# Moving the carry input's reduction behind the Q projection, and issuing two x loads earlier

## The chip, the cores and the metric

The kernel runs on all 8 cores of one Trainium2 chip. Each core works on its own 1024 tokens; no core waits for another. The metric is the device time of the slowest core, in microseconds. The profile is one execution, recorded on the slowest core (core 4 here).

## What is computed

One layer: a gated linear recurrence in place of attention, a layer norm around it, a gated feed-forward network, and a second layer norm. For x of shape (4, 2048, 2048), with 16 heads of 128 and an inner width of 8192:

```python
q = x @ Wq; v = x @ Wv                       # per head
state[t] = lam * state[t-1] + v[t]           # lam = sigmoid(beta), one per head
y = q * state
y = layernorm(y) * ln_g + ln_b
x = layernorm(x + (y * silu(x @ Wg)) @ Wo)   # without scale and bias
x = layernorm(x + (silu(x @ Wgate) * (x @ Wup)) @ Wdown)
```

Each batch row of 2048 tokens is shared by two cores. The core with the second half needs the state at the end of the first half. It gets it without talking to the other core: since the recurrence is linear, the state is (sum over t of lam^(1023-t) x[t]) @ Wv. The inner sum, "z" below, is a matrix of 16 heads by 2048, taken over the first half's tokens, the input x_car. A flag (cflag) makes it zero on cores that hold a first half; they do the same work.

## The kernel before

The program is written by hand for each engine: every block under `@blk.tensor`, `@blk.vector` and so on is appended to that engine's queue in the order of the source, and each engine works through its queue in order. Waits are on semaphores that count an engine's finished instructions (sT, sV, sS, sP) or a transfer's landing. All tensors that TensorE multiplies are bf16. Weights and x are float32 in memory and are cast by the transfer, so these loads are issued by GpSimd (the software queue, q0 in the profile). SyncE (SP) issues only the small inputs, the x loads of the second layer norm (1 MB each, float32) and the stores.

The stages, in TensorE's order:

- **x transposes (L242).** x_loc arrives in two halves of 2048 KB in bbuf (L172, L188), is transposed in 128x128 tiles and copied to tbuf by VectorE (L253).
- **decay, wpow, wredT (L262 to L328).** 16 rounds, one for each head, go from VectorE (L269, L272) to GpSimd (L279) to ScalarE (L287, L290) and back; then 8 rounds of iota on GpSimd (L302), VectorE (L312), ScalarE (L319) and VectorE (L325) make wredT, the powers of lam. TensorE has no part in it.
- **z (L342 to L399).** Eight steps, one for each 256 columns: 8 matmuls of wredT with x_car in vbuf into bank 5 (L350), then VectorE copies the 16x256 result to zsb, a part of sscr (L360). All steps use bank 5, so each waits for the copy before it. A cast (L368), two groups of 8 transposes (L384) and their copies (L394) give zT. TensorE waits for x_car and for wredT ahead of the first step (L346, L347).
- **Q (L403 to L443).** Eight panels of Wq, each 1024 KB in bf16, in two slots of warena. A panel is 4 groups of 16 matmuls of 512 columns (L424). GpSimd issues panels 0 and 1 at L340, behind the 8 iotas of its queue, and panel pi when panel pi - 2 has been used (L408). Both slots are separate from the two that Wv uses.
- **V (L449 to L505).** Eight panels of Wv. For each, 16 matmuls of zT with the panel (L465), which give the carried state, then 8 groups of 16 matmuls for v (L487), copied into vbuf, over x_car. TensorE waits for zT ahead of the first (L462).
- **Scan and gate (L555 to L679)**, the sums for the first norm (L705, L709), its statistics and their broadcast over the partitions (L759, L760, semaphore value l1bc_done).
- **y2 (L767 to L797).** 32 groups of 4 operations on VectorE. Each goes through a float32 temporary of 128x512, which is sscr[:, 0:512]:

```python
tmp = sscr[:, 0:NT]                       # L782
v.tensor_mul(tmp, ysl, p[n2][:, 0:NT])    # L783
v.tensor_add(tmp, tmp, p[2 + n2][...])    # L785
v.tensor_scalar(tmp, tmp, ln_g, ln_b)     # L787
v.tensor_mul(gsl, tmp, gsl)               # L792
```

- **Wo (L801 to L846)**, then the second norm: SyncE loads x in 8 pieces into two halves of sscr (L861). Pieces 0 and 1 wait for the end of y2 (L858), since the temporary is in sscr; piece ci waits for VectorE's use of piece ci - 2 (L860). VectorE adds each to the result (L872).
- **FFN (L1008 to L1171)**, 64 pairs of gate and up groups and the down products, and the last norm with its stores.

x_car is issued by GpSimd at L193, behind a wait for the second half of x (L192) and ahead of all of GpSimd's work for decay. It is 4096 KB in bf16. sqscr is a bf16 buffer of 128x2048 that holds the squares for the sums (L693, read by L709) and the squares of the second and third norm.

Of the kernel before, what the change touches and what calls it, by code (L numbers as in the profile page):

```python
# [7 lines left out]
F32 = mybir.dt.float32  # L8
# [30 lines left out]
def build_program(c: Cfg):  # L39
# [72 lines left out]
    def tick(inst, e, k=1):  # L112
        inst.then_inc(semmap[e], k)
        cnt[e] += k
        return cnt[e]
# [6 lines left out]
    def dtick(inst, name):  # L122
        ds[name][1] += 16
        inst.then_inc(ds[name][0], 16)
        return (name, ds[name][1])

    def dwait(eng_obj, key):
        name, v = key
        eng_obj.wait_ge(ds[name][0], v)
# [4 lines left out]
    def wtb(eng_obj, idx):  # L134
        if idx in bank_r:
            e, n = bank_r[idx]
            eng_obj.wait_ge(semmap[e], n)
# [23 lines left out]
    @blk.sync  # L161
    def _(sy):
        dtick(sy.dma_start(llrow[:1, :H], beta16), "small")
        dtick(sy.dma_start(llrow[:1, H:H + 1], cflag), "small")
        dtick(sy.dma_start(lngb[:, 0:KT], lng_col), "small")
        mil["small_in"] = dtick(sy.dma_start(lngb[:, KT:2 * KT], lnb_col),
                                "small")

    @blk.gpsimd
    def _(g):  # L170
        h2 = NCH // 2
        mil["x_bf0"] = dtick(g.dma_start(  # L172
            AP(bbuf, 0, [[KT * TOK, 128], [D, h2], [1, D]]),
            AP(x_loc.tensor, 0, [[D, 128], [128 * D, h2], [1, D]])), "xh0")
        g.iota(tscr[:, 0:128], [[1, 128]], base=0, channel_multiplier=-1,
               allow_small_or_imprecise_dtypes=True)
        g.iota(tscr[:, 128:256], [[1, 128]], base=1, channel_multiplier=0,
               allow_small_or_imprecise_dtypes=True)
        g.memset(ident[:, :], 1.0)
        g.memset(epsc[:, :], 1e-5)  # L180
        g.memset(ones_r[:1, :], 1.0)
        mil["iotas"] = tick(g.memset(onesb_c[:, :], 1.0), "P")
        g.wait_ge(sP, mil["iotas"])
        mil["ident"] = tick(g.affine_select(
            ident[:, :], ident[:, :], [[1, 128]], ALU.is_equal, 0.0,
            base=0, channel_multiplier=-1), "P")
        dwait(g, mil["x_bf0"])
        mil["x_bf"] = dtick(g.dma_start(  # L188
            AP(bbuf, h2 * D, [[KT * TOK, 128], [D, NCH - h2], [1, D]]),
            AP(x_loc.tensor, h2 * 128 * D,  # L190
               [[D, 128], [128 * D, NCH - h2], [1, D]])), "xh1")
        dwait(g, mil["x_bf"])  # L192
        mil["x_car"] = dtick(g.dma_start(  # L193
            AP(vbuf, 0, [[NCH * D, 128], [D, NCH], [1, D]]),
            AP(x_car.tensor, 0, [[D, 128], [128 * D, NCH], [1, D]])), "x")

    @blk.scalar
    def _(sc):
# [137 lines left out]

    @blk.gpsimd
    def _(g):
        for pi in range(min(2, NPAN)):
            mil[("wqp", pi)] = panel_dma(g, "q", pi, pi % 2)  # L340

    for n in range(D // PW):  # L342
        @blk.tensor
# [53 lines left out]
    mil["zT_done"] = cnt["V"]  # L397
    bank_r[7] = ("V", mil["zT_done"])
    bank_r[6] = ("V", mil["zT_done"])  # L399

    qgrp = 0
    NDT = PW // 128
    for pi in range(NPAN):  # L403
        slot = pi % 2
        if pi >= 2:
            @blk.gpsimd
            def _(g, pi=pi, slot=slot):
                g.wait_ge(sT, mil[("qpdone", pi - 2)])  # L408
                mil[("wqp", pi)] = panel_dma(g, "q", pi, slot)
        for dtl in range(NDT):  # L410
            dt = pi * NDT + dtl
            for n2 in range(NN2):
                bk = qgrp % 4

                @blk.tensor
                def _(t, pi=pi, slot=slot, dt=dt, dtl=dtl, n2=n2, bk=bk,
                      qgrp=qgrp):
                    if dtl == 0 and n2 == 0:
                        dwait(t, mil[("wqp", pi)])
                        if pi == 0:  # L420
                            t.wait_ge(sV, mil["xT_done"])
                    wtb(t, bk)
                    for k in range(KT):
                        inst = t.matmul(  # L424
                            p[bk][:, 0:NT],
                            warena[:, slot * WSL + k * PW + dtl * 128:
                                   slot * WSL + k * PW + (dtl + 1) * 128],
                            tbuf[:, k * TOK + n2 * NT: k * TOK + (n2 + 1) * NT],
                            start=(k == 0), stop=(k == KT - 1))
                    mil[("qmm", qgrp)] = tick(inst, "T")  # L430
                    bank_w[bk] = ("T", cnt["T"])
                    if dtl == NDT - 1 and n2 == NN2 - 1:
                        mil[("qpdone", pi)] = cnt["T"]

                @blk.vector
                def _(v, dt=dt, n2=n2, bk=bk, qgrp=qgrp):
                    v.wait_ge(sT, mil[("qmm", qgrp)])
                    tick(v.tensor_copy(
                        qbuf[:, dt * TOK + n2 * NT: dt * TOK + (n2 + 1) * NT],
                        p[bk][:, 0:NT]), "V")  # L440
                    mil[("qev", qgrp)] = cnt["V"]
                    bank_r[bk] = ("V", cnt["V"])
                qgrp += 1  # L443
    mil["q_done"] = cnt["V"]
    if c.stop == "Q":
        return dbg_finish()

    vgrp = 0
    for pi in range(NPAN):  # L449
# [318 lines left out]
    for n2 in range(NN2):  # L768
        for pi in range(NPAN):
            for dtl in range(NDT):  # L770
                dt = pi * NDT + dtl
                ggrp = pi * NDT * NN2 + dtl * NN2 + n2

                @blk.vector
                def _(v, dt=dt, n2=n2, ggrp=ggrp):
                    if first_y2[0]:
                        first_y2[0] = False
                        v.wait_ge(sT, mil["l1bc_done"])
                    v.wait_ge(sS, mil[("gsil", ggrp)])
                    v.wait_ge(sV, cnt["V"])  # L780
                    ysl = qbuf[:, dt * TOK + n2 * NT: dt * TOK + (n2 + 1) * NT]
                    tmp = sscr[:, 0:NT]  # L782
                    tick(v.tensor_mul(tmp, ysl, p[n2][:, 0:NT]), "V")  # L783
                    v.wait_ge(sV, cnt["V"])
                    tick(v.tensor_add(tmp, tmp, p[2 + n2][:, 0:NT]), "V")  # L785
                    v.wait_ge(sV, cnt["V"])
                    tick(v.tensor_scalar(tmp, tmp, lngb[:, dt:dt + 1],  # L787
                                         lngb[:, KT + dt:KT + dt + 1],
                                         ALU.mult, ALU.add), "V")
                    v.wait_ge(sV, cnt["V"])  # L790
                    gsl = bbuf[:, dt * TOK + n2 * NT: dt * TOK + (n2 + 1) * NT]
                    inst = v.tensor_mul(gsl, tmp, gsl)  # L792
                    mil[("y2", ggrp)] = tick(inst, "V")
                if n2 == NN2 - 1:
                    mil[("y2dt", dt)] = cnt["V"]
        mil[("y2h", n2)] = cnt["V"]
# [54 lines left out]
    for ci in range(NCH):  # L851
        xsl = (ci % 2) * D
        mc = ci * 8

        @blk.sync
        def _(sy, ci=ci, xsl=xsl):
            if ci < 2:
                sy.wait_ge(sV, mil["y2_done"])  # L858
            else:
                sy.wait_ge(sV, mil[("l2res", ci - 2)])  # L860
            mil[("xld", ci)] = dtick(sy.dma_start(  # L861
                AP(sscr, xsl, [[SFREE, 128], [1, D]]),
                AP(x_loc.tensor, ci * 128 * D, [[D, 128], [1, D]])),
                "xld%d" % (ci % 2))

        @blk.vector
        def _(v, ci=ci, xsl=xsl, mc=mc):
            dwait(v, mil[("xld", ci)])
            if ci == 0:
                v.wait_ge(sV, mil["attn_done"])  # L870
            rsl = qbuf[:, ci * D:(ci + 1) * D]
            inst = v.scalar_tensor_tensor(rsl, rsl, 1.0, sscr[:, xsl:xsl + D],  # L872
                                          ALU.mult, ALU.add,
                                          accum_out=mscr[:, mc:mc + 1])
            mil[("l2res", ci)] = tick(inst, "V")

        @blk.vector
        def _(v, ci=ci, mc=mc):
            v.wait_ge(sV, cnt["V"])
            rsl = qbuf[:, ci * D:(ci + 1) * D]  # L880
            inst = v.scalar_tensor_tensor(sqscr[:, 0:D], rsl, 1.0, rsl,
                                          ALU.mult, ALU.mult,
                                          accum_out=mscr[:, mc + 1:mc + 2])
            mil[("l2sq", ci)] = tick(inst, "V")
# [433 lines left out]
```

## Time and profile before

| | us |
|---|---|
| median of 2 runs | 2363.17 |
| lowest and highest | 2359.66, 2366.68 |
| profiled execution | 2362.57 |
| its span, slowest core | 2361.0 |
| spans of the 8 cores | 2335.0 to 2361.0 |

| engine | busy us | share of the span |
|---|---|---|
| TensorE, matmuls (PE) | 1915.7 | 81% |
| VectorE (DVE) | 581.1 | 25% |
| ScalarE (ACT) | 373.7 | 16% |
| GpSimd (POOL) | 220.3 | 9% |

In the profile, L12 is line 12 of the kernel before, and "out<-in" names what an instruction writes and reads. Times of rows in order of time count from the start of the span. "[62.81 <-DVE wredT L325]" behind a row is how long the engine was idle before it and what ended that. PEld is TensorE's loading of weights, which overlaps its matmuls. The granted clock is a share of full speed (2.4 GHz). The time from the issue of a transfer to its landing is given in us.

### The profile page before, as it was taken

How to read it: one execution, taken by the hardware profiler on the slowest of the kernel's cores; microseconds unless marked ns; L12 is line 12 of the kernel's file. 1: busy time of each engine (PE TensorE's matmuls, PEld its weight loads, DVE VectorE, ACT ScalarE, POOL GpSimd, SP SyncE). 2: the span in 40 equal slices, each digit the busy share in tenths (PEclk: the TensorE clock that was granted, in tenths of full speed). 3: DMA queues.
4: the chain of work that ended last, by engine and by line, in shares of the span. 5: the costliest groups of instructions: out<-in, count | busy, mean ns of one | idle time of the engine just before them, and what ended most of it. 6: DMA issues, size and time to landing. Idle time of an engine off the chain costs nothing.

```text
span 2361.0 us, 25535 instructions; the slowest of 8 cores (2335.0 to 2361.0 us)
## 1 busy us (share of the span) xinstructions
PE 1915.7 (81%) x9898; PEld 962.8 (41%) x9898; DVE 581.1 (25%) x1351; ACT 373.7 (16%) x424; POOL 220.3 (9%) x230
## 2 busy tenths in 40 slices
PE   2199999962299029999999999999999999997550
PEld 2044885421266024444444444444444444443220
DVE  3121224467611640100111111111111111111154
ACT  1500003520000022222121121112112111200002
POOL 0100000000000001111111111111111111100000
PEclk9999999985699559999999999999999999999775
DMA  8347464520152706989787697687768768732403
GB/s 122 42 60 97 51 78 54 72 36 0 36 72 38 142 1 56 79 80 94 67 83 77 55 94 78 74 76 79 78 59 92 79 71 81 76 49 36 61 10 142
DMA packets 368325, 161.04 MB, mean 68 GB/s; under 512 B 265812, under 2 KB 364116, under 8 KB 366164
## 3 DMA queue, kind: packets, MB, share of 16 engines
q0 software_dynamic: 365616, 142.62, 56.5%
q1 hardware_dynamic: 2596, 16.79, 1.8%
q8 instruction: 85, 1.39, 0.2%
q14 instruction: 28, 0.23, 0.0%
HBM read 293.62 MB, written 8.39 MB: 128 GB/s over the span
## 4 chain that ended last, share of the span: by engine, by line
PE 78%; DVE 9%; DMA 7%; issue 3%; ACT 2%; POOL 0%; DVEq 0%; ACTq 0%; POOLq 0%; SPq 0%
PE p L1128 19%; PE p L1034 18%; PE p L1065 18%; PE p L827 6%; PE p L487 5%; PE p L424 5%; PE p L585 5%; DMA warena<-wd_t 2%; DMA warena<-wgu_t 2%; DMA bbuf<-x_loc 1%; DMA sscr<-x_loc 1%; DVE sscr L783 1%; DVE sscr L785 1%; DVE bbuf L792 1%; DVE sscr L787 1%
## 5 line engine op out<-in xcount | busy, mean ns | idle before, releaser
L1034 PE MATMUL p<-tbuf,warena 128*128 128x512 bf16 x2048 | 466.0, 381 | 6.8 <-DMA warena<-wgu_t 5.1
L1065 PE MATMUL p<-tbuf,warena 128*128 128x512 bf16 x2048 | 464.5, 380 | 5.6 <-DMA warena<-wgu_t 5.6
L1052 ACT ACT_TABLE_LOAD x128 | 164.2, 1283 | 1023.2 <-PE p L1034 1023.2
L1034 PEld LDWEIGHTS p<-tbuf,warena 128*128 128x128 bf16 x2048 | 201.0, 98 | 251.2 <-issue 12.2
L1065 PEld LDWEIGHTS p<-tbuf,warena 128*128 128x128 bf16 x2048 | 200.6, 98 | 248.8 <-issue 8.3
L1128 PE MATMUL p<-warena,vbuf 128*128 128x512 bf16 x1024 | 232.0, 390 | 39.5 <-DMA warena<-wd_t 38.4
L991 POOL DMA_DIRECT2D warena<-wgu_t x128 | 146.2, 1148 | 879.4 <-PE p L1065 845.1
L1128 PE MATMUL p<-warena,qbuf 128*128 128x512 bf16 x1024 | 222.3, 379 | 0.0
L827 PE MATMUL p<-warena,bbuf 128*128 128x256 bf16 x1024 | 146.3, 277 | 87.9 <-DVE bbuf L792 43.6
L1144 DVE TENSOR_TENSOR bbuf<-bbuf,p 128x512 bf16<-128x512 bf16 x128 | 88.0, 688 | 402.9 <-PE p L1128 402.9
L1128 PEld LDWEIGHTS p<-warena,vbuf 128*128 128x128 bf16 x1024 | 101.7, 100 | 169.1 <-issue 54.5
L827 PEld LDWEIGHTS p<-warena,bbuf 128*128 128x128 bf16 x1024 | 100.2, 98 | 135.3 <-issue 97.6
L1128 PEld LDWEIGHTS p<-warena,qbuf 128*128 128x128 bf16 x1024 | 100.2, 98 | 120.8
L1085 DVE TENSOR_TENSOR vbuf<-sscr,p 128x512 bf16<-128x512 f32 x64 | 44.0, 688 | 412.2 <-PE p L1065 412.2
L1085 DVE TENSOR_TENSOR qbuf<-sscr,p 128x512 bf16<-128x512 f32 x64 | 44.0, 688 | 401.8 <-PE p L1065 401.8
L585 PE MATMUL p<-tbuf,warena 128*128 128x512 bf16 x512 | 114.0, 381 | 0.0
L487 PE MATMUL p<-warena,tbuf 128*128 128x256 bf16 x1024 | 113.2, 273 | 0.0
L424 PE MATMUL p<-tbuf,warena 128*128 128x512 bf16 x512 | 112.4, 383 | 0.0
L487 PEld LDWEIGHTS p<-warena,tbuf 128*128 128x128 bf16 x1024 | 99.5, 98 | 13.2 <-issue 1.7
L601 ACT ACT_TABLE_LOAD x32 | 41.1, 1283 | 323.0 <-PE p L585 323.0
L955 PE MATMUL ptr<-ident,bbuf 128*128 128x128 bf16 x64 | 8.1, 307 | 96.0 <-DVE bbuf L930 96.0
L1052 ACT ACTIVATE sscr<-p 128x512 f32<-128x512 f32 x128 | 76.4, 597 | 1.4
(125 smaller groups left out, 841.3 us busy)
## 6 DMA issues: line engine op xcount, KB each, us to landing
warena<-wgu_t POOLq DMA_DIRECT2D x128, 512.0 KB, 11.7
warena<-wd_t POOLq DMA_DIRECT2D x32, 1024.0 KB, 14.6
warena<-wq POOLq DMA_DIRECT2D x8, 1024.0 KB, 10.9
warena<-wv POOLq DMA_DIRECT2D x8, 1024.0 KB, 10.2
warena<-wg POOLq DMA_DIRECT2D x8, 1024.0 KB, 10.5
warena<-wo POOLq DMA_DIRECT2D x8, 1024.0 KB, 10.3
sscr<-x_loc SPq DMA_DIRECT2D x8, 1024.0 KB, 9.9
out_loc<-sscr SPq DMA_DIRECT2D x8, 1024.0 KB, 4.2
```

Of the source, the lines that this page charges most:

```text
L424: inst = t.matmul(p[bk][:, 0:NT], warena[:, slot * WSL + k * PW + dtl * 128: slot * WSL + k * PW + (dtl + 1) * 128], tbuf[:, k * TOK + n2 ...
L487: inst = t.matmul(p[bk][:, 0:PW], tbuf[:, k * TOK + ci * 128: k * TOK + (ci + 1) * 128], warena[:, slot * WSL + k * PW: slot * WSL + (k + ...
L585: inst = t.matmul(p[bk][:, 0:NT], warena[:, slot * WSL + k * PW + dtl * 128: slot * WSL + k * PW + (dtl + 1) * 128], tbuf[:, k * TOK + n2 ...
L601: inst = sc.activation(bbuf[:, dt * TOK + n2 * NT: dt * TOK + (n2 + 1) * NT], p[bk][:, 0:NT], AF.Silu)
L827: inst = t.matmul(p[bk][:, 0:PW], bbuf[:, k * TOK + ci * 128: k * TOK + (ci + 1) * 128], warena[:, slot * WSL + k * PW: slot * WSL + (k + ...
L991: return dtick(g.dma_start(AP(warena, slot * GUSL, [[WARENA, 128], [OPW, KT], [1, OPW]]), AP(wgu_t.tensor, col0, [[2 * INTER, 128], [128 * ...
L1034: inst = t.matmul(p[gbk][:, 0:NT], warena[:, (j % 2) * GUSL + k * OPW + ot * 128: (j % 2) * GUSL + k * OPW + (ot + 1) * 128], tbuf[:, k * ...
L1052: inst = sc.activation(sscr[:, SIL_OFF + (gg % 2) * NT: SIL_OFF + (gg % 2 + 1) * NT], p[gbk][:, 0:NT], AF.Silu)
L1065: inst = t.matmul(p[ubk][:, 0:NT], warena[:, (2 + j % 2) * GUSL + k * OPW + ot * 128: (2 + j % 2) * GUSL + k * OPW + (ot + 1) * 128], tbuf ...
L1085: inst = v.tensor_mul(buf[:, off + ot * TOK + n2 * NT: off + ot * TOK + (n2 + 1) * NT], sscr[:, SIL_OFF + (gg % 2) * NT: SIL_OFF + (gg % 2 ...
L1128: inst = t.matmul(p[bk][:, 0:512], buf[:, off + ot * TOK + ci * 128: off + ot * TOK + (ci + 1) * 128], warena[:, WD_OFF + sub * WDSL + klo ...
L1144: inst = v.tensor_add(asl, asl, p[bk][:, 0:512])
```

## The change

Two independent edits.

First, on GpSimd the wait for x_bf and the load of x_car move from the head of its queue to a place behind the issue of Wq panels 0 and 1; and the whole z block, on TensorE and on VectorE, moves from ahead of Q to behind Q, ahead of V. Its instructions are the same. The waits of the z block for x_car, for wredT and for zbf move with it.

Second, the temporary of y2 moves from sscr to sqscr (seen as float32), and x loads 0 and 1 of the second norm wait for the broadcast matmuls ahead of y2 in place of the end of y2.

```diff
@@ -189,10 +189,7 @@
             AP(x_loc.tensor, h2 * 128 * D,
                [[D, 128], [128 * D, NCH - h2], [1, D]])), "xh1")
-        dwait(g, mil["x_bf"])
-        mil["x_car"] = dtick(g.dma_start(
-            AP(vbuf, 0, [[NCH * D, 128], [D, NCH], [1, D]]),
-            AP(x_car.tensor, 0, [[D, 128], [128 * D, NCH], [1, D]])), "x")
+
@@ -336,67 +333,12 @@
     @blk.gpsimd
     def _(g):
+        dwait(g, mil["x_bf"])
         for pi in range(min(2, NPAN)):
             mil[("wqp", pi)] = panel_dma(g, "q", pi, pi % 2)
-
-    for n in range(D // PW):
-        @blk.tensor
-        def _(t, n=n):
-            if n == 0:
-                dwait(t, mil["x_car"])
-                t.wait_ge(sV, mil["wred_done"])
...
-    mil["zT_done"] = cnt["V"]
-    bank_r[7] = ("V", mil["zT_done"])
-    bank_r[6] = ("V", mil["zT_done"])
+        mil["x_car"] = dtick(g.dma_start(
+            AP(vbuf, 0, [[NCH * D, 128], [D, NCH], [1, D]]),
+            AP(x_car.tensor, 0, [[D, 128], [128 * D, NCH], [1, D]])), "x")
 
     qgrp = 0
     NDT = PW // 128
@@ -444,6 +386,65 @@
     mil["q_done"] = cnt["V"]
     if c.stop == "Q":
         return dbg_finish()
+
+    for n in range(D // PW):
+        @blk.tensor
+        def _(t, n=n):
+            if n == 0:
+                dwait(t, mil["x_car"])
+                t.wait_ge(sV, mil["wred_done"])
+            wtb(t, 5)
...
+    mil["zT_done"] = cnt["V"]
+    bank_r[7] = ("V", mil["zT_done"])
+    bank_r[6] = ("V", mil["zT_done"])
@@ -779,7 +780,7 @@
                     v.wait_ge(sS, mil[("gsil", ggrp)])
                     v.wait_ge(sV, cnt["V"])
                     ysl = qbuf[:, dt * TOK + n2 * NT: dt * TOK + (n2 + 1) * NT]
-                    tmp = sscr[:, 0:NT]
+                    tmp = sqscr[:, 0:2 * NT].bitcast(F32)
                     tick(v.tensor_mul(tmp, ysl, p[n2][:, 0:NT]), "V")
@@ -855,7 +856,7 @@
             if ci < 2:
-                sy.wait_ge(sV, mil["y2_done"])
+                sy.wait_ge(sT, mil["l1bc_done"])
             else:
```

## Rows read from the trace of the kernel before

**Rows 1.** The page: software DMA queue (packets, MB, share); chain that ended last, by engine

```profile
q0 software_dynamic: 365616, 142.62, 56.5%
...
PE 78%; DVE 9%; DMA 7%; issue 3%; ACT 2%; POOL 0%; DVEq 0%; ACTq 0%; POOLq 0%; SPq 0%
```

**Rows 2.** Busy us of each engine in a stretch, granted clock, DMA share, GB/s

```profile
50.00:100.00 50.00, 0.00 (x0) 0.00 (x0) 8.70 (x37) 32.87 (x53) 5.05 (x20) 1.00 0.31 54
```

**Rows 3.** Timeline (start, us, what), landing of x_car, chain in time

```profile
37.11 0.89 POOL L193 DMA_DIRECT2D vbuf<-x_car  x1 [16.09 <-DMA bbuf<-x_loc]
...
108.90 1.86 PE L350 MATMUL p<-vbuf,wredT 128*16 128x256 bf16 x8 [62.81 <-DVE wredT L325]
120.40 1.03 PE L350 MATMUL p<-vbuf,wredT 128*16 128x256 bf16 x8 [0.66 <-DVE sscr L360]
125.46 1.21 DVE L368 CAST sscr<-sscr 16x2048 bf16<-16x2048 f32 x1
127.86 0.67 DVE L394 COPY zT<-p 128x16 bf16<-128x16 bf16 x8
...
vbuf<-x_car POOLq DMA_DIRECT2D x1, 4096.0 KB, 29.3
...
127.36 112.30 PE p L424 x512
...
239.66 1.84 PE p L465 x16
```

**Rows 4.** Timeline and landing (min/median/max) of the first two wq panels

```profile
105.30 2.33 POOL L332 DMA_DIRECT2D warena<-wq  x2 [0.32 <-issue]
...
DMA to landing us min/median/max: 13.2/15.3/17.3
```

**Rows 5.** Granted clock in a stretch; timeline of TensorE around a gap

```profile
128.00:130.00 2.00, 2.00 (x6) 0.76 (x5) 0.52 (x8) 0.00 (x0) 0.00 (x0) 0.50 0.04 8
...
1114.39 5.22 PE L1065 MATMUL p<-tbuf,warena 128*128 128x512 bf16 x16 [5.62 <-DMA warena<-wgu_t]
1119.45 3.62 PE L1034 MATMUL p<-tbuf,warena 128*128 128x512 bf16 x16
1122.90 3.62 PE L1065 MATMUL p<-tbuf,warena 128*128 128x512 bf16 x16
```

**Rows 6.** Panel issues and landings: three in a row, then one alone at 143.5

```profile
212.92 1.14 POOL L332 DMA_DIRECT2D warena<-wq  x1 [12.88 <-PE p L424]
214.05 2.29 POOL L332 DMA_DIRECT2D warena<-wv  x2
...
DMA to landing us min/median/max: 12.0/15.4/18.8
DMA to landing us min/median/max: 18.8/21.0/23.2
...
DMA to landing us min/median/max: 10.2/10.2/10.2
```

**Rows 7.** FFN: issue of wd_t, wait for the wgu_t behind it, median landing

```profile
1094.32 1.78 POOL L1000 DMA_DIRECT2D warena<-wd_t  x2
...
1106.04 24.68 DMA warena<-wgu_t
...
warena<-wgu_t POOLq DMA_DIRECT2D x128, 512.0 KB, 11.7
```

**Rows 8.** DMA busy tenths in 40 slices of 104 to 128 and 36 to 70

```profile
DMA  0000000579999999999999999999997200000000
...
DMA  0000179999999989899999899999989999300000
```

**Rows 9.** Loads 0 and 1 of x, their reader L872, the first y2 operation L783

```profile
DMA to landing us min/median/max: 5.2/6.2/7.3
...
L872 DVE SCALAR_TENSOR_TENSOR qbuf<-qbuf,sscr x8: 2285/2286/2292, 770.9 to 820.3; 128x2048 bf16<-128x2048 bf16 x8
...
L783 DVE TENSOR_TENSOR sscr<-qbuf,p x32: 687/687/689, 536.3 to 630.7; 128x512 f32<-128x512 bf16 x32
```

More of the change, by code:

```diff
@@ L338, in _ @@
     def _(g):
+        dwait(g, mil["x_bf"])
         for pi in range(min(2, NPAN)):
             mil[("wqp", pi)] = panel_dma(g, "q", pi, pi % 2)
+        mil["x_car"] = dtick(g.dma_start(
+            AP(vbuf, 0, [[NCH * D, 128], [D, NCH], [1, D]]),
+            AP(x_car.tensor, 0, [[D, 128], [128 * D, NCH], [1, D]])), "x")
+    qgrp = 0
+    NDT = PW // 128
+    for pi in range(NPAN):
+        slot = pi % 2
+        if pi >= 2:
+            @blk.gpsimd
+            def _(g, pi=pi, slot=slot):
+                g.wait_ge(sT, mil[("qpdone", pi - 2)])
+                mil[("wqp", pi)] = panel_dma(g, "q", pi, slot)
+        for dtl in range(NDT):
+            dt = pi * NDT + dtl
+            for n2 in range(NN2):
+                bk = qgrp % 4
+                @blk.tensor
+                def _(t, pi=pi, slot=slot, dt=dt, dtl=dtl, n2=n2, bk=bk,
+                      qgrp=qgrp):
+                    if dtl == 0 and n2 == 0:
+                        dwait(t, mil[("wqp", pi)])
+                        if pi == 0:
+                            t.wait_ge(sV, mil["xT_done"])
+                    wtb(t, bk)
+                    for k in range(KT):
+                        inst = t.matmul(
+                            p[bk][:, 0:NT],
+                            warena[:, slot * WSL + k * PW + dtl * 128:
+                                   slot * WSL + k * PW + (dtl + 1) * 128],
+                            tbuf[:, k * TOK + n2 * NT: k * TOK + (n2 + 1) * NT],
+                            start=(k == 0), stop=(k == KT - 1))
+                    mil[("qmm", qgrp)] = tick(inst, "T")
+                    bank_w[bk] = ("T", cnt["T"])
+                    if dtl == NDT - 1 and n2 == NN2 - 1:
+                        mil[("qpdone", pi)] = cnt["T"]
+                @blk.vector
+                def _(v, dt=dt, n2=n2, bk=bk, qgrp=qgrp):
+                    v.wait_ge(sT, mil[("qmm", qgrp)])
+                    tick(v.tensor_copy(
+                        qbuf[:, dt * TOK + n2 * NT: dt * TOK + (n2 + 1) * NT],
+                        p[bk][:, 0:NT]), "V")
+                    mil[("qev", qgrp)] = cnt["V"]
+                    bank_r[bk] = ("V", cnt["V"])
+                qgrp += 1
+    mil["q_done"] = cnt["V"]
+    if c.stop == "Q":
+        return dbg_finish()
     for n in range(D // PW):
@@ L399, in build_program @@
     bank_r[6] = ("V", mil["zT_done"])
[L401 to L413, printed above, removed]
-                @blk.tensor
[L416 to L446, printed above, removed]
     vgrp = 0
```

## Prediction

> **What bounds the kernel now.** I read the page first, then the busy time by stage, then the order of time in the stages that the change touches, and last the landings of the transfers. On the page the chain that ended last runs through TensorE for 78% of the span [rows 1]; the stages show where it does not: from 50 to 100 us TensorE does nothing, while ScalarE is busy for 32.9 of the 50 [rows 2]. From 127.36 on the chain lies on TensorE without a break, all 512 matmuls of Q in one piece of 112.30 us and V behind them [rows 3]. The reader is to see two things in these rows: at the front of the kernel another engine sets the time, and once Q has begun, what is added on TensorE's queue before V is added to the end.
>
> The order of time in the front shows what the idle stretch ends on. The carry input (x_car) is issued at 37.11 us and lands 29.3 us later, at 66.4, but the first z matmul (L350) starts at 108.90, released by VectorE's wredT (L325) after 62.8 us of waiting [rows 3]. So x_car has 42.5 us of slack today, and the decay and wredT chain on VectorE, ScalarE and GpSimd sets the start. The same chain also holds back the Q weights: GpSimd issues the first two wq panels at 105.30 and 106.48, after its last iota (L302). They land after 13.2 and 17.3 us, at 118.5 and 123.8 [rows 4]. The z block runs from 108.90 to 127.36, 18.5 us, and about half of it (108.9 to 118.5) lies under the landing of the first panel, which Q would have waited for anyway. Q then takes its 112.30 us and the V stage starts at 239.66 [rows 3].
>
> **Change, part 1: Q before z.** I follow the start of V, since all behind it keeps its order.
>
> (a) Start of Q. GpSimd's wait for x_bf is over long before its new place, and the wq issues stay behind the same iota, so they stay at 105.3. Panel 0 is needed at once: 118.5, plus 0.2 for the wait to end, an estimate (125.46 + 1.21 for the cast, the two transpose groups and their hand-overs all fit into 1.9 us [rows 3]). 118.7 - 127.36 = -8.7 us.
>
> (b) Clock. Q now starts on a TensorE that has been idle since the transposes. A dense start after little work costs: the granted clock is 0.50, that is 1.2 GHz, from 128 to 130 us, when Q has just begun. Q took 112.30 us where 512 matmuls at the steady 3.45 us per 16 (1119.45 to 1122.90) make 110.4 [rows 5], so its slow start cost 1.9 us. I take +1.9 for the cold start; the ramp of today moves to V, which now comes behind the gappy z block, and cancels.
>
> (c) Panel 2. x_car is now issued third, at about 107.6, behind two panels. What counts is who comes next in the queue: panel 2 is issued when panel 0 is used up, 118.7 + 13.8 + 1.9 = 134.4, and all of these are in the one software queue (q0) of the page [rows 1]. Three panels issued back to back at 212.92, 214.05 and 215.21 land after 12.0, 18.8 and 23.2 us, at 224.9, 232.9 and 238.4: one behind the other, 5.5 to 8 us apart, where a panel that has the queue to itself lands after 10.2 [rows 6]. In the FFN a wgu_t load issued at 1106.04, behind two wd_t loads issued 11 to 12 us earlier, lands after 24.7 us against a median of 11.7 [rows 7]. So the queue serves in order of issue. In the transfer shares cut into 40 slices the two panels' traffic fills 108.2 to about 122.6, 3 us behind their issue and 1 us before the last landing; x_car's fills 40.0 to 65.2, 25.2 us [rows 8]. Behind the panels x_car runs from 122.6 to 147.8 and lands near 149. Panel 2 adds 7.2 us (two panels in 14.4), and the landing 1: it lands at 156.0. The Trainium skill ("DMA: Bandwidth & Descriptors", Queues, rings and completion order) says that each DMA engine consumes one ring's descriptors in ring order; by that rule panel 2 waits for all of x_car, as here; if two transfers instead shared the engines, the sum would be the rival's below.
>
> TensorE needs panel 2 at 118.7 + 2 x 13.8 + 1.9 = 148.2 and gets it at 156.2, 0.2 after landing: +8.0 us. After a gap the clock is low again: the group behind the 5.6 us gap, at 1114.39, was 5.22 us busy against 3.62 for the next one, so +1.6 [rows 5]. Panel 3 is issued near 148.4, queues behind panel 2 and lands near 163 (one 7.2 us step later), before 156.2 + 1.6 + 13.8 = 171.6. From there a panel is issued 13.8 us ahead and needs 10 to 12: hidden as today.
>
> (d) z behind Q. Nothing covers it now. Once warm, a z step is eight matmuls and the copy that the next step waits for, since all use one bank. Three steps fill 120.40 to 125.46, 1.7 us each, so 8 x 1.7 = 13.6; from the last copy through the cast and the transposes is 125.46 to 127.36 = 1.9; and V, unlike Q today, waits for the second copy of zT too (127.86 + 0.67), 1.3 more [rows 3]. Together +16.8 us. x_car has landed by then, and the first wv panels, issued behind the last wq panel, have over 25 us for the 23.2 that such a pair took.
>
> Sum: -8.7 + 1.9 + 8.0 + 1.6 + 16.8 = **+19.6 us**. V starts near 259.3.
>
> **Change, part 2: x loads of the second layer norm.** Loads 0 and 1 are issued behind the broadcast matmuls (about 536 us, where L783 begins) in place of the end of y2, whose last group begins at 630.7. They land after 7.3 us at most, by about 641, and their first reader starts at 770.9 [rows 9]. They are hidden by some 130 us today; earlier issue gains nothing. Loads 2 and later still wait for l2res of ci - 2, so what this stage waits for them stays. Load 0 sits on SP's queue alone, with nothing behind it but its own kind. What could be lost is VectorE's speed while a load lands, and the temporary's new home in sqscr. L872 took 2285 to 2292 ns in all eight cases, some with a load under way; L783 is 687 to 689 ns in all 32 [rows 9], and the new temporary has the same type and size. I take 0 for both; the spread of 2 ns over the 4 x 32 operations bounds each side at 0.3 us.
>
> **Total.** The profiled execution was 2362.57 us (span 2361.0), 0.6 under the median 2363.17. 2362.6 + 19.6 = **2382.2 us**, +0.8%. A measurement of this kernel can tell about 2%, 47 us, from no change, so this is "same" by that bound though it is a loss by its mechanism.
>
> **Rivals.**
> - The queue shares (22%). If panel 2 moves beside x_car instead of behind it, from 134.4 + 3 = 137.4, it takes twice 7.2 us and lands near 152.8: the stall is 4.8, the sum +16.4; if it is not late at all, (c) falls out and -8.7 + 1.9 + 16.8 = +10.0, 2372.6. For it: panel 0 lands after 13.2 us with one behind it and 10.2 alone, so the overlap isn't nil. Against it: the landings of [rows 6, 7]. The Trainium skill's fit for one transfer on this path ("DMA: Bandwidth & Descriptors", Anatomy of one DMA), 2.0 us plus bytes over 436 GB/s, would give x_car's 4.19 MB 11.6 us and so no stall, this rival's lower end; x_car's 29.3 us contradicts it.
> - z or x_car dearer (8%). The first z step of today has its eight matmuls in 1.86 us, where the one at 120.40 has 1.03 [rows 3]. If the gaps between z's steps let the clock fall, all eight cost 0.83 more: +6.6. If x_car's 25.2 us grow by the share by which a panel's landing varies in [rows 6] (10.2 to 12.0, 18%), that is 4.5 more. Both: 2393.3.
> - Not slower (4%). Only part 2 can pay: if sqscr as the temporary made each of the 128 operations on it quicker by 19.6 / 128 = 0.15 us, the y2 stage would give back all of part 1. It decides from 0.15 us out of 0.69; L783's spread of 2 ns speaks against it. Time: 2362.
> - Slower by over 2% (4%): x_car and panel 2, now beside the other cores' panels, take 28 us more than today, that is x_car at double its time. Time: 2410. The first panel of a row stays within 10.2 to 13.2 us [rows 4, 6], so it is unlikely.
>
> **Chances.** Forecast 62%, sharing 22%, dearer 8%, not slower 4%, over 2% slower 4%. The range takes the first three: from 2371 (no stall and half of the panel's 3 us by which it lands later with one behind it) to 2394. The forecast's own range is 2377 to 2388. Faster by over 2% would need a gain of 47 us, and no case has one; 1% is left for it out of the fourth case. Within 2%: 95%. Slower: 4%.
>
> **What would show it.** Right: first L424 matmul near 118.7, not 127.4; a gap of about 8 us on TensorE near 148, released by warena<-wq; x_car landing near 149 with panel 2 after 156; z steps of 1.7 us from about 240; V from about 259. Loads 0 and 1 on SP near 536, and every later stage unchanged but shifted by some 20 us. Wrong: no gap at 148 (the queue does not serve in order), z steps of 2.5 us (the clock fell), or a y2 group that is not 3.05 us, today's (630.7 - 536.3) / 31.

## The result, and the profile after

| | before | changed |
|---|---|---|
| median us | 2365.41 (12 runs) | 2382.70 (13 runs) |
| profiled execution us, its span | 2362.57, 2361.0 (core 4) | 2388.16, 2386.6 (core 0) |
| mean of the eight cores' spans in the profile | 2352.9 | 2374.6 |

The ratio is 1.0074 with a 95% interval of 1.0054 to 1.0094, that is 17.5 us slower (12.8 to 22.2). A second measurement of the changed kernel, in the last group of runs, gave 1.0079 (1.0061 to 1.0097), 18.7 us. The ratios leave disturbed executions out (a few per kernel had one die, or both, at a lower clock), so they are not ratios of the medians.

The page's chain that ended last, by engine, has moved a little from TensorE to the transfers (before in [rows 1]):

```profile
PE 74%; DMA 10%; DVE 9%; issue 3%; ACT 2%; POOL 0%; DVEq 0%; ACTq 0%; POOLq 0%; SPq 0%
```

The order of time in GpSimd's queue of the changed kernel (lines are those of its own source: L329 issues the wq panels, L339 x_car), and then the time to landing of panel 0, of x_car and of panel 2, min/median/max of one transfer each:

```profile
106.47 2.34 POOL L329 DMA_DIRECT2D warena<-wq  x2 [0.38 <-issue]
108.79 0.90 POOL L339 DMA_DIRECT2D vbuf<-x_car  x1
135.62 1.15 POOL L329 DMA_DIRECT2D warena<-wq  x1 [25.93 <-PE p L366]
149.43 1.14 POOL L329 DMA_DIRECT2D warena<-wq  x1 [12.67 <-PE p L366]
...
DMA to landing us min/median/max: 12.9/12.9/12.9
...
DMA to landing us min/median/max: 44.8/44.8/44.8
...
DMA to landing us min/median/max: 23.9/23.9/23.9
```

Panel 0 lands at 106.47 + 12.9 = 119.4. x_car, issued third, needs 44.8 us in place of the 29.3 of [rows 3], and lands at 153.6. Panel 2, issued at 135.62, needs 23.9 and lands at 159.5, behind x_car. A panel alone took 10.2 [rows 6].

What TensorE makes of it. The first three rows are pieces of the chain in order of time (the landing of panel 0, the first matmuls of Q, the landing of panel 2), the others the order of time on TensorE (L366 Q, L398 z, L432 the transposes of zT, L466 the first matmuls of the V stage; [rows 3] has those 16 in 1.84 us):

```profile
106.47 12.86 DMA warena<-wq
119.95 12.11 PE p L366 x49
...
135.62 23.95 DMA warena<-wq
...
159.81 6.36 PE L366 MATMUL p<-tbuf,warena 128*128 128x512 bf16 x20 [10.93 <-DMA warena<-wq]
...
244.67 1.04 PE L398 MATMUL p<-vbuf,wredT 128*16 128x256 bf16 x8
246.38 1.03 PE L398 MATMUL p<-vbuf,wredT 128*16 128x256 bf16 x8 [0.66 <-DVE sscr L408]
...
256.56 1.03 PE L398 MATMUL p<-vbuf,wredT 128*16 128x256 bf16 x8 [0.67 <-DVE sscr L408]
259.58 0.35 PE L432 MATMUL ptr<-ident,sscr 16*128 16x16 bf16 x8 [1.98 <-DVE sscr L416]
...
261.55 3.57 PE L466 MATMUL p<-warena,zT 128*16 128x256 bf16 x16 [1.40 <-DVE zT L442]
```

Q begins at 119.95 ([rows 3]: 127.36), stands still for 10.93 us up to 159.81, z's steps are 1.70 us each (244.67 to 256.56 is seven of them), and V begins at 261.55 (239.66). The next rows give busy time and, third from the end, the granted clock of three stretches: it falls in the gap and is at 0.50, 1.2 GHz, when Q resumes and when V begins.

```profile
150.00:159.00 9.00, 0.00 (x0) 0.00 (x0) 0.00 (x0) 0.00 (x0) 0.57 (x1) 0.69 1.30 166
160.00:162.00 2.00, 2.00 (x6) 0.69 (x5) 0.00 (x0) 0.00 (x0) 0.00 (x0) 0.50 1.02 139
262.00:264.00 2.00, 2.00 (x11) 1.25 (x10) 0.00 (x0) 0.00 (x0) 0.00 (x0) 0.50 0.00 0
```

The second edit. SP issues the x loads 0 and 1 at 559.67, ahead of y2; then their landing, the first operation of y2 (L784) and the reader of the loads (L873):

```profile
559.67 281.64 SPq L862 DMA_DIRECT2D sscr<-x_loc  x8
...
DMA to landing us min/median/max: 4.8/5.8/6.9
...
L784 DVE TENSOR_TENSOR sqscr<-qbuf,p x32: 686/687/689, 559.8 to 654.2; 128x512 f32<-128x512 bf16 x32
...
L873 DVE SCALAR_TENSOR_TENSOR qbuf<-qbuf,sscr x8: 2286/2286/2293, 794.4 to 847.8; 128x2048 bf16<-128x2048 bf16 x8
```

Against [rows 9] nothing has changed but the name of the temporary: 687 ns is 687 ns, and 2286 ns is 2286 ns.

One core is one sample, so here are the means over all eight cores, from the first and last instruction of each line on each core. They are my own sums over the by-line view of the eight cores. "Q, first to last" is the start of the first to the start of the last matmul. The V stage and what follows are measured from start to start.

| mean of 8 cores, us | before | changed | difference |
|---|---|---|---|
| start of Q | 125.8 | 116.6 | -9.2 |
| Q, first to last | 112.9 | 125.9 | +13.0 |
| end of Q to start of V | 0.3 | 17.2 | +16.9 |
| start of V | 239.0 | 259.7 | +20.7 |
| V stage | 132.3 | 134.0 | +1.7 |
| gate and scan to start of Wo | 167.5 | 167.4 | -0.1 |
| start of Wo to start of FFN | 344.3 | 343.6 | -0.7 |
| FFN | 1383.4 | 1383.7 | +0.3 |

The changed kernel loses 22.4 us by the end of the V stage (20.7 + 1.7), and nothing behind it moves by as much as 1 us on the mean. The profiled execution is the longest of the ten that the ratio uses (2378.14 to 2388.16), so the 21.7 us between the two profiles' mean spans are more than the 17.5 of the ratio; why not all of the 22.4 us shows in the time is taken up at the end.

### The profile page after: what moved, and what is told of

Read it like the earlier page. It is cut to its first block, busy times and chain, and to the rows that moved or that the text cites. A ratio compares the mean times of both kernels' runs of the same rounds, so it can differ in the third digit from the quotient of the medians.

```text
span 2386.6 us, 25388 instructions; the slowest of 8 cores (2363.3 to 2386.6 us)
## 1 busy us (share of the span) xinstructions
PE 1906.7 (80%) x9751; PEld 962.1 (40%) x9898; DVE 580.9 (24%) x1351; ACT 373.7 (16%) x424; POOL 220.6 (9%) x230
## 3 DMA queue, kind: packets, MB, share of 16 engines
HBM read 293.62 MB, written 8.39 MB: 127 GB/s over the span
## 4 chain that ended last, share of the span: by engine, by line
PE 74%; DMA 10%; DVE 9%; issue 3%; ACT 2%; POOL 0%; DVEq 0%; ACTq 0%; POOLq 0%; SPq 0%
PE p L1129 18%; PE p L1066 17%; PE p L1035 17%; PE p L828 6%; PE p L488 5%; PE p L586 5%; PE p L366 4%; DMA warena<-wgu_t 3%; DMA warena<-wd_t 2%; DMA warena<-wq 2%; DMA bbuf<-x_loc 1%; DMA sscr<-x_loc 1%; DVE sqscr L786 1%; DVE sqscr L784 1%; DVE bbuf L793 1%
## 5 line engine op out<-in xcount | busy, mean ns | idle before, releaser
L1066 PEld LDWEIGHTS p<-tbuf,warena 128*128 128x128 bf16 x2048 | 200.8, 98 | 258.2 <-issue 18.7
L1035 PEld LDWEIGHTS p<-tbuf,warena 128*128 128x128 bf16 x2048 | 201.0, 98 | 249.7 <-issue 11.3
L366 PE MATMUL p<-tbuf,warena 128*128 128x512 bf16 x501 | 113.3, 387 | 84.6 <-DMA warena<-wq 84.1
L828 PEld LDWEIGHTS p<-warena,bbuf 128*128 128x128 bf16 x1024 | 100.4, 98 | 135.1 <-issue 96.7
L366 PEld LDWEIGHTS p<-tbuf,warena 128*128 128x128 bf16 x512 | 50.8, 99 | 146.9 <-issue 89.0
```

The lines of the kernel that those rows point to most:

```text
L366: inst = t.matmul(p[bk][:, 0:NT], warena[:, slot * WSL + k * PW + dtl * 128: slot * WSL + k * PW + (dtl + 1) * 128], tbuf[:, k * TOK + n2 ...
L828: inst = t.matmul(p[bk][:, 0:PW], bbuf[:, k * TOK + ci * 128: k * TOK + (ci + 1) * 128], warena[:, slot * WSL + k * PW: slot * WSL + (k + ...
L1035: inst = t.matmul(p[gbk][:, 0:NT], warena[:, (j % 2) * GUSL + k * OPW + ot * 128: (j % 2) * GUSL + k * OPW + (ot + 1) * 128], tbuf[:, k * ...
L1066: inst = t.matmul(p[ubk][:, 0:NT], warena[:, (2 + j % 2) * GUSL + k * OPW + ot * 128: (2 + j % 2) * GUSL + k * OPW + (ot + 1) * 128], tbuf ...
```

## The experiments

My theory: the loss is wholly in the first edit, and it has two parts, z without cover (16.8 us) and panel 2 waiting in the software queue behind x_car (8 to 11 us), against 9 us won at the start of Q. Rivals: that the queue shares, that panels are late for another reason than x_car's place, and that the second edit has a part in it.

### Each edit alone

Only the first edit (the temporary and the x loads as in the kernel before):

```diff
-                    tmp = sqscr[:, 0:2 * NT].bitcast(F32)
+                    tmp = sscr[:, 0:NT]
...
-                sy.wait_ge(sT, mil["l1bc_done"])
+                sy.wait_ge(sV, mil["y2_done"])
```

> Only the first edit: z and x_car behind Q; the temporary of y2 and the x loads as in the kernel before. My theory (the whole loss is the first edit) expects the same as the changed kernel: V starts about 155.6 us after GpSimd's last iota against 134.8 in the kernel before, a gap of 8 to 12 us on TensorE inside Q ended by warena<-wq, and a time 15 to 21 us over before. The rival (the early x loads or the new temporary cost or save something) expects it to differ from the changed kernel's +17 us by more than 4 us.

Measured: ratio 1.0076 (1.0040 to 1.0112), 18.0 us over before; V starts 157.0 us after the last iota on the mean of the cores (before 135.1, changed 155.6). The order of time on TensorE has the gap of the changed kernel:

```profile
163.48 6.82 PE L366 MATMUL p<-tbuf,warena 128*128 128x512 bf16 x20 [11.33 <-DMA warena<-wq]
```

Only the second edit, the same two lines the other way round on the kernel before:

> Only the second edit: the temporary of y2 in sqscr, x loads 0 and 1 behind the broadcast matmuls; z ahead of Q. My theory: nothing moves, ratio 0.999 to 1.001, a y2 group stays 3.05 us and the reader L872 still starts directly behind the last Wo copy. The rival (loads land beside y2 and slow VectorE, or the temporary is cheaper) expects y2 groups other than 3.05 us and a time more than 3 us off.

Measured: ratio 0.9992 (0.9947 to 1.0037). The first y2 operation and the reader of the loads:

```profile
L783 DVE TENSOR_TENSOR sqscr<-qbuf,p x32: 686/687/689, 537.2 to 631.6; 128x512 f32<-128x512 bf16 x32
...
L872 DVE SCALAR_TENSOR_TENSOR qbuf<-qbuf,sscr x8: 2285/2289/2293, 771.7 to 822.3; 128x2048 bf16<-128x2048 bf16 x8
```

(631.6 - 537.2) / 31 = 3.05 us for a y2 group, as before. So the first edit carries the whole loss (18.0 us, the changed kernel 17.5 to 18.7), and the second none that its rows show; the ratio alone would allow -12.6 to +8.8 us. The mean of the eight cores' spans scatters less than the slowest core. Over the executions that the ratio uses it is 2355.1 us here and 2355.2 in the kernel before, and 2376.0 with the first edit alone.

This run also shows how far one profile can be trusted. Ahead of V it has the same instructions as the kernel before, yet its V starts 137.3 us after the last iota on the mean of the cores, 2.2 us more; waits of 1.1 to 2.6 us for a panel of Wq late in Q, on three cores, are a part of it. A difference of 2 us between the starts of V in two profiles shows nothing.

### x_car back at its old place

```diff
                [[D, 128], [128 * D, NCH - h2], [1, D]])), "xh1")
+        dwait(g, mil["x_bf"])
+        mil["x_car"] = dtick(g.dma_start(
+            AP(vbuf, 0, [[NCH * D, 128], [D, NCH], [1, D]]),
+            AP(x_car.tensor, 0, [[D, 128], [128 * D, NCH], [1, D]])), "x")
...
             mil[("wqp", pi)] = panel_dma(g, "q", pi, pi % 2)
-        mil["x_car"] = dtick(g.dma_start(
-            AP(vbuf, 0, [[NCH * D, 128], [D, NCH], [1, D]]),
-            AP(x_car.tensor, 0, [[D, 128], [128 * D, NCH], [1, D]])), "x")
```

> The changed kernel with the load of x_car back at its old place at the head of GpSimd's queue (37 us); z stays behind Q. My theory (panel 2 waits behind x_car in the one software queue): the gap inside Q is gone, panel 2 lands 10 to 12 us after its issue, V starts about 145 us after the last iota (134.8 - 8.7 + 1.9 + 16.8), and the time is 8 to 11 us over before. A rival (panels are late because the first two are used up 9 us sooner, or because transfers are slower beside a busy TensorE) expects a gap of some 8 to 11 us to stay and the time to stay 17 to 20 over before.

Measured: 1.0007 (0.9978 to 1.0035), +1.7 us. I measured it again, next to the changed kernel:

> z behind Q with x_car early, again with more rounds. Its trace has V 7.3 us later and the V stage 1.6 us longer; the first timing had +1.7 us with an interval of -5 to +8. If all of the front's loss reaches the end, it is 7 to 9 us over before, ratio 1.003 to 1.004; if later stages swallow some of it, under 4 us.

> The changed kernel again, to be compared on one chip with the two below. Its V starts 20.5 us later than before on the mean of the cores and its V stage is 1.7 us longer; I expect 17 to 22 us over before, ratio 1.007 to 1.0095.

Measured: 1.0014 (1.0002 to 1.0027), +3.3 us (0.5 to 6.4); the changed kernel beside it 1.0079. TensorE's waits for wq in Q, in the first and in the second run of this kernel (us in total, times, longest):

```profile
PE p L367 <- DMA warena<-wq: 72.8, 1, 72.8
...
PE p L367 <- DMA warena<-wq: 72.7, 2, 72.2
```

The wait is the one ahead of panel 0, and a second of 0.5 us in one of them; the gap of 10.9 us is gone. V starts 142.4 and 141.8 us after the last iota, where I expected 145; panels 2 and 3 land 9.2 to 10.4 us after their issue on every core. So the place of x_car in the queue made the gap, and this is not a matter of the panels being used sooner. Moving x_car alone gives back 15.4 of the 18.7 us. The rest of the miss, +3.3 in place of 8 to 11, is taken up below.

### x_car twice

A second transfer of the same size, into bbuf, which is free there, between panel 1 and x_car. Nobody uses it. (Not shown: ScalarE waits for it before it first writes into bbuf, in the gate stage.)

```diff
+        g.wait_ge(sT, mil[("xtr", ngr - 1)])
+        mil["x_dup"] = dtick(g.dma_start(
+            AP(bbuf, 0, [[KT * TOK, 128], [D, NCH], [1, D]]),
+            AP(x_car.tensor, 0, [[D, 128], [128 * D, NCH], [1, D]])), "xdup")
         mil["x_car"] = dtick(g.dma_start(
```

> The changed kernel with a second transfer of x_car's size, to bbuf (free by then), issued between wq panel 1 and x_car. It does work that nobody uses. Order theory: panel 2 waits for both, so the gap inside Q grows from 10.9 by one more x_car (25.2 us of traffic) to about 36 us, and the time is about 43 us over before. The rival (transfers in the queue share the engines) expects panel 2 to take at most three times 7.2 us from 137, a gap of no more than 15 us and a time of at most 25 us over before.

GpSimd's queue on core 0, and the first matmuls of panel 2 on the slowest core:

```profile
106.75 2.34 POOL L329 DMA_DIRECT2D warena<-wq  x2 [0.37 <-issue]
109.07 0.90 POOL L340 DMA_DIRECT2D bbuf<-x_car  x1
109.94 0.90 POOL L343 DMA_DIRECT2D vbuf<-x_car  x1
...
187.75 12.61 PE L370 MATMUL p<-tbuf,warena 128*128 128x512 bf16 x44 [36.00 <-DMA warena<-wq]
```

The gap is 36.0 us. Over the cores V starts 182.3 us after the last iota, 26.7 more than in the changed kernel, against 25.2 us of traffic of one x_car. Only two executions count, too few for a ratio; the faster is 2408.04 us against 2361.22 for the fastest of before, 47 over, and on the mean of the eight cores' spans it is 42.6 us (expected about 43). On the eight cores the gaps are 35.2 to 38.2 us, in the changed kernel 10.0 to 12.4. Sharing would have let panel 2 through after 15 us at most. Length ahead in the queue comes out one for one in the gap: this settles that the queue serves in order.

### x_car in four pieces

One piece of 1024 KB behind panels 1, 2, 3 and 4 each. The helper replaces the one load of x_car behind panel 1, and is called again behind the issue of each later panel until the pieces are used up:

```diff
+    def car_piece(g, np=4):
...
+        mil["x_car"] = dtick(g.dma_start(
+            AP(vbuf, k * q * D, [[NCH * D, 128], [D, q], [1, D]]),
+            AP(x_car.tensor, k * q * 128 * D,
+               [[D, 128], [128 * D, q], [1, D]])), "x")
...
                 mil[("wqp", pi)] = panel_dma(g, "q", pi, slot)
+                car_piece(g)
```

> The changed kernel with x_car cut into four transfers of 1024 KB, one behind wq panels 1, 2, 3 and 4 each, so that no panel has more than one piece ahead of it. Order theory: a panel and a piece are 7.2 + 6.3 us of traffic, inside the 13.8 us that a panel is used, so panel 2 lands before it is needed or at most 3 us late; V starts 142 to 146 us after the last iota (the mean of the eight cores is 142.4 with x_car early, 155.6 in the changed kernel). Rival (any x_car traffic beside Q slows the panels): the gap stays 8 us or more.

```profile
136.10 1.18 POOL L329 DMA_DIRECT2D warena<-wq  x1 [27.05 <-PE p L378]
137.27 0.72 POOL L342 DMA_DIRECT2D vbuf<-x_car  x1
149.92 1.17 POOL L329 DMA_DIRECT2D warena<-wq  x1 [11.93 <-PE p L378]
151.08 0.72 POOL L342 DMA_DIRECT2D vbuf<-x_car  x1
...
PE p L378 <- DMA warena<-wq: 73.6, 1, 73.6
```

One wait for wq on this core, the one ahead of panel 0, and no second one of more than 0.6 us on any other. V starts 142.4 us after the last iota, ratio 1.0022 (0.9971 to 1.0073). By the start of V, x_car beside Q costs nothing as long as no panel stands behind more than one piece. The same bytes in one transfer cost a gap of 11 us and 13 us of Q.

### z on two banks

On the kernel with x_car early, z's steps alternate between banks 5 and 4.

```diff
-                inst = t.matmul(p[5][0:H, 0:PW],
+                inst = t.matmul(p[5 - n % 2][0:H, 0:PW],
...
-                               p[5][0:H, 0:PW]), "V")
+                               p[5 - n % 2][0:H, 0:PW]), "V")
```

> The kernel with x_car early and z behind Q, with z's steps alternating between banks 5 and 4, so that a step doesn't wait for the copy before it. If the 16.8 us of z are eight times (matmuls and copy in a row), the seven waits of 0.66 us and more go: z's matmuls span about 8 us in place of 12.7 and V starts 4 to 5 us sooner than with one bank. Rival (VectorE's copies or a falling clock set the step): less than 2 us.

```profile
232.34 7.15 PE L399 MATMUL p<-vbuf,wredT 128*16 128x256 bf16 x64
241.48 0.34 PE L433 MATMUL ptr<-ident,sscr 16*128 16x16 bf16 x8 [1.98 <-DVE sscr L417]
```

All 64 z matmuls are now one piece of 7.15 us; in the changed kernel they span 244.67 to 257.6. V starts 136.0 us after the last iota, 6.4 (or 5.8 against the second run) less than with one bank. I had expected 4 to 5. Of these, 5.8 us lie between the end of Q and the start of V (17.2 with one bank, 11.4 here, on the mean). Ratio 0.9981 (0.9948 to 1.0015): about where before is, so two banks pay for what is left of the move.

### Q from the start

The front is bound by the chain of decay and wredT, which Q doesn't need. Here the wq panels are issued when x has landed, x_car goes in four pieces, and the 24 rounds of that chain are emitted one behind each copy of a Q group:

```diff
...
+    rounds = [(decay_round, h) for h in range(H)] + \
+             [(wred_round, st) for st in range(NCH)]
...
                 qgrp += 1
+                if rounds:
+                    f, a = rounds.pop(0)
+                    f(a)
```

> A version meant to beat both: Q starts right behind the transposes of x. The wq panels 0 and 1 are issued when x has landed (37 us), x_car follows in four pieces behind panels 1 to 4, and the 16 decay rounds and 8 wredT rounds are woven into VectorE's, ScalarE's and GpSimd's queues, one behind each copy of a Q group; z stays behind Q. If the front is bound by that chain alone, Q starts at 48 to 52 us, takes 112 to 116, and V starts at about 180 in place of 239: 55 to 60 us under before, ratio 0.974 to 0.978. A rival (the rounds take longer than the 3.45 us of a Q group and hold back its copies, so TensorE waits for banks) expects Q to take 25 us more or longer, ratio 0.985 to 0.99.

Measured: 0.9711 (0.9570 to 0.9852), about 68 us under before, more than the 55 to 60 that I expected; the interval is wide because only two executions count, and by itself it leaves open whether the gain is 2%. With two banks for z besides:

> The version with Q from the start, and z's steps alternating between two banks. Expected 4 to 5 us under the one with one bank, V at about 175; a time of 2302 to 2310 us where before stands at 2363 to 2369.

> Q from the start and two banks for z, again with more rounds. Its trace has V 65 us sooner than before; I expect 62 to 72 us under before, ratio 0.970 to 0.974.

Measured: 0.9685 (0.9588 to 0.9781), at 2289 to 2294 us where I expected 2302 to 2310, and the second time 0.9710 (0.9695 to 0.9725): 2293.0 us, 68.6 under before. V starts at 173.7 us on the mean of the cores in the first profile, where I expected 175, so what the first expectation lacked does not lie ahead of V. In the second trace, GpSimd's first issues, the start of Q, two copies of Q groups on VectorE with a round's two operations between them, and three pieces of the chain (the landing of panel 3, which held TensorE for 1.90 us, z, V):

```profile
38.12 2.29 POOL L261 DMA_DIRECT2D warena<-wq  x2 [17.14 <-DMA bbuf<-x_loc]
40.40 0.72 POOL L274 DMA_DIRECT2D vbuf<-x_car  x1
...
51.96 28.27 PE L378 MATMUL p<-tbuf,warena 128*128 128x512 bf16 x123 [4.85 <-DMA warena<-wq]
...
60.05 0.69 DVE L392 CAST qbuf<-p 128x512 bf16<-128x512 f32 x1 [2.37 <-PE p L378]
60.99 0.29 DVE L293 TENSOR_SCALAR sscr<-tscr,llbc 128x128 f32<-128x128 f32 x1 [0.24 <-DVE qbuf L392]
61.19 0.28 DVE L296 TENSOR_SCALAR sscr<-tscr,llbc 128x128 f32<-128x128 f32 x1
63.51 0.69 DVE L392 CAST qbuf<-p 128x512 bf16<-128x512 f32 x1 [2.04 <-PE p L378]
...
82.69 13.88 DMA warena<-wq
...
168.14 7.16 PE p L417 x64
...
179.22 2.35 PE p L485 x16
```

Q starts at 51.96. A round's two operations (L293, L296) sit between two copies of Q groups (L392), which still follow each other every 3.46 us, the pace of TensorE. Q takes 113.7 us on the mean of the cores (112.9 before), so the rival, in which the rounds hold back its copies, is out. V starts at 179.22, on the mean of the cores at 174.3 against 239.0. What is left are waits of 4.7 to 6.0 us for panel 0 on four of the cores, and of at most 1.9 us at a time inside Q.

## Why the prediction was right, point by point

The predicted time was 2382.2 us, and the changed kernel's median is 2382.7. That the total is nearer than its parts is luck: a term that did not belong into the sum (b) stood in for most of what another was short of (c), and the median of the kernel before, over more runs, is 2.8 us above the 2362.6 that the prediction added to. What was right is the mechanism of (a), (c) and (d). By the ratio the loss is 17.5 to 18.7 us, against +19.6.

- **(a) Start of Q, -8.7.** Measured -9.2 on the mean. x_car's issue behind the two panels did not delay panel 0: 12.9 us on the slowest core, 13.2 before.
- **(b) Cold start, +1.9.** The size is right, the place is wrong. With x_car early Q takes 112.6 us from first to last matmul, before 112.9: Q paid for a slow start in both. What is new is a slow start of the V stage, 1.7 us, at 1.2 GHz from 262 to 264. I had written that today's ramp "moves to V ... and cancels" and added one for Q: one is right, but it falls behind the start of V, so it did not belong into a sum that ends there. The 145 us that I expected for x_car early had the same 1.9 in it; without it they are 143, measured 142.4 and 141.8.
- **(c) Panel 2, +8.0 and +1.6.** The mechanism stands, on the evidence of three runs (early, twice, in pieces). The size was too small: the gap is 10.9 us on the slowest core, and panel 2 lands 23.9 us after its issue, where I had 21.6. x_car landed at 153.6, not 149; 1.2 us of that is this core's later start (106.47 in place of 105.30), and most of the rest is panel 1: with x_car behind it, it lands 20.2 us after its issue, at 127.8, where it took 17.3 with nothing behind it [rows 4]. x_car follows 25.8 us later. On all eight cores panel 1 lands after 16.9 to 21.2 us, before after 14.8 to 18.3. Q is 13.0 us longer. I had 11.5, of which 1.9 is the term of (b), so the panel was short by 3.4: 9.6 expected, 13.0 measured. The gap is 11.0 us on the mean of the cores (8.0 expected), and the slow matmuls behind it cost 2.0 (1.6 expected): 20 of them take 6.36 us, at 0.216 us each they would take 4.3.
- **(d) z behind Q, +16.8.** Measured +16.9. The steps are 1.70 us, so the clock did not fall inside z, and the "dearer" rival falls. In the kernel before it was z that ran on the low clock, for its first three steps and a part of the fourth: they are 2.53 us apart there. These two rows are its second and its fifth step:

```profile
111.43 1.87 PE L350 MATMUL p<-vbuf,wredT 128*16 128x256 bf16 x8 [0.67 <-DVE sscr L360]
...
118.70 1.03 PE L350 MATMUL p<-vbuf,wredT 128*16 128x256 bf16 x8 [0.67 <-DVE sscr L360]
```

The granted clock in that profile is 1.00 from 108 to 116 us all the same. Here the spacing of equal matmuls tells the level, and the granted clock does not.
- **Part 2, 0.** Nothing in its rows, and nothing in its time beyond the interval.
- **The end, +19.6.** By the start of V 20.7, by the end of the V stage 22.4, but the time shows 17.5 to 18.7. I had taken it that all that is added ahead of V is added to the end. For the kernel with x_car early it is plainer: 6.7 us later at V, 8.3 with the V stage (its second profile), and 3.3 in the time. Two things make up a part of this. One is the metric: over the executions that the ratios use, the mean of the eight cores' spans is 20.2 us over before in the changed kernel (second measurement) and 5.4 with x_car early, so more of the loss arrives than the slowest core shows. The other is the single profile of before, as the second edit alone shows. Against that run, in the same group, the V stage ends 22.2 us later with the first edit alone, 7.1 with x_car early and 47.4 with x_car twice; the mean spans are 20.9, 3.9 and 42.7 longer. What is left are 1 to 5 us. Of the stages behind V the FFN differs most between the profiles: with x_car early (second profile) it takes 1377.7 us from start to start of the last matmul, before 1383.4, and there TensorE waits less for weights. In before, slowest core:

```profile
PE p L1128 <- DMA warena<-wd_t: 38.4, 6, 11.8
PE p L1065 <- DMA warena<-wgu_t: 5.6, 1, 5.6
```

In the kernel with x_car early, second run, slowest core (the lines are shifted by two):

```profile
PE p L1130 <- DMA warena<-wd_t: 31.1, 6, 9.1
PE p L1067 <- DMA warena<-wgu_t: 7.4, 1, 7.4
```

Summed over both, the mean of the cores is 42.5 us before and 37.9 here; 45.6 with the second edit alone; 43.1 and 38.8 in the two profiles of the changed kernel; and 38.2 to 40.5 in seven other profiles of kernels with Q ahead of z. The waits with z ahead of Q are mostly some 2 to 5 us longer. This is a correlation between two profiles of the one kind and ten of the other, and a weak one: two cores make up the 45.6 (52.2 and 65.2 us, the other six 41.3 on the mean), and the changed kernel's own first profile has 43.1. Whether the order of z and Q has a part in it, and how, is not shown.

The rival of the sharing queue is out by the doubled x_car, and so is the Trainium skill's fit for one transfer ("DMA: Bandwidth & Descriptors", Anatomy of one DMA) as a price here: it gives x_car 11.6 us by its 4.19 MB, or, an estimate by the 8.39 MB that it reads as float32, 21.2; the trace has 29.3 alone and 44.8 behind two panels. The same page of the Trainium skill says that on each DMA engine descriptors are consumed in ring order (Queues, rings and completion order; the sentence stands there in the paragraph on the queues of SP and ACT). The landings in GpSimd's queue agree with it: panel 2 lands 23.9 us after its issue behind one x_car, and 48.2 to 51.2 behind two.

## What to carry to other kernels

A load that is not urgent, put into a queue ahead of one that is, holds it back by all of its length that is still to run, even if both are "prefetched": count what stands in front of the next urgent load, and cut the patient one into pieces that fit between. Moving small, serial work (z) off the head of TensorE's queue only pays if it was alone there: half of it lay under a weight load, and behind Q it lay under nothing. And when an engine idles at the start, ask which work does not need the chain that it waits for; here that was Q, and letting it go first, with the chain woven in behind it (and x_car in pieces, and two banks for z), was worth 68.6 us where the change as made lost 17.5.

## What the runs showed of the hardware that I had not expected

In all thirteen profiles the two cores of a pair (0 and 1, 2 and 3, and so on) do not run alike. One of them is some 2 us ahead from its load of x on, and gets the first wq panel some 4 us sooner after its issue than the other. Which of the two it is changes from profile to profile: cores 0, 2, 5 and 6 in the kernel before, cores 1, 2, 4 and 7 in the changed one. In the kernel before, core 6 and core 7, landing of the first two panels (min/median/max):

```profile
DMA to landing us min/median/max: 9.4/12.1/14.8
```

```profile
DMA to landing us min/median/max: 13.2/15.2/17.3
```

9.4 us and 13.2 us for panel 0, with the first iota chain of core 6 also 2.4 us ahead. All four pairs show it (9.4 to 10.0 against 13.2 to 14.2). In kernels with Q ahead of z this distance goes into the start of Q: 113.4 against 119.6 in the changed kernel, cores 2 and 3. In twelve of the thirteen profiles the slowest core is a late one of its pair, so the start of Q read on an early core would be about 6 us off. It also bears on the prediction's argument for the rival of sharing, panel 0 after 13.2 us with one panel behind it and 10.2 alone: that is core 4, a late one. On the early cores of the same profile panel 0 lands after 9.4 to 10.0 us with panel 1 behind it, and panel 2, alone, after 9.4 to 9.7 on three of the four, so those 3 us need no overlap inside the queue. That the later core waits while both load at once is what it looks like; no run took one core's load away to show it.
